# Products that nobody reads, in TensorE's planned idle time ahead of the first scores and past the last values

## What was changed

After the order is made, the plan goes over TensorE's list. For each pair of neighbouring steps it takes the planned gap between the end of the first (`until`) and the start of the second, less 0.4 us, and puts one product into each 0.33 us of it. It does so only where the second step is not between the first "exp" and the last "av". A product is 128x128 by 128x512 in bf16, written to bank 1 of `mb`, which nobody reads then. In the head the operands are zeros; in the tail they are the identity and a mask, after a wait for all the maxima.

```diff
+WARM_PE, WARM_SPARE = 0.33, 0.4
...
+    until: float = 0.0
...
+                order[e][-1][1].until = free[e]
...
+            order[e][-1][1].until = free[e]
         t += 0.05
+    begun = min(s for s, ev in order["pe"] if ev.kind == "exp")
+    ended = max(s for s, ev in order["pe"] if ev.kind == "av")
+    warmed = []
+    for (s, ev), (s_next, _) in zip(order["pe"], order["pe"][1:]):
+        warmed.append((s, ev))
+        n = int((s_next - ev.until - WARM_SPARE) / WARM_PE)
+        if n > 0 and not begun < s_next < ended:
+            warmed.append((ev.until, Event("warm", i=n, first=s < ended)))
+    order["pe"] = warmed + order["pe"][-1:]
...
-        if e.run is None and e.core is None:
+        if e.run is None and e.kind in prelude:
...
+            def keep_warm(e):
+
+                pe.wait_ge(pool_const, 1)
+                weights, moving = zeros[:, 0, 0:P], zeros.rearrange("p c t -> p (c t)")
+                if not e.first:
+                    pe.wait_ge(max_used, len([e for _, e in ORDER["dve"] if e.kind in ("max", "turn")]) + 2)
+                    weights, moving = identb[:], maskk_add[:, 0:2, :].rearrange("p t q -> p (t q)")
+                for _ in range(e.i):
+                    nc.tensor.matmul(mb[:, 1, :], weights, moving, start=True, stop=True)
...
-                    {"max": scores_for_maxima, ...}, chain_steps)
+                    {"warm": keep_warm, "max": scores_for_maxima, ...}, chain_steps)
```

More of the change, by code:

```diff
@@ L1340, in _ @@
             in_plan("pe", {"magnitude sums": sum_magnitudes, "ready": ready},
-                    {"max": scores_for_maxima, "turn": turn_maxima, "exp": scores, "av": value_sums}, chain_steps)
+                    {"warm": keep_warm, "max": scores_for_maxima, "turn": turn_maxima, "exp": scores, "av": value_sums}, chain_steps)
         @block.scalar
```

## The computation

```python
x = x + _L0_attn_ref(_layernorm(x), ...)             # linear attention, 16 heads, causal
x = x + _L0_xattn_ref(_layernorm(x), ctx, ctx, mask) # 16 heads, 512 keys, masked
x = x + _L0_ffn_ref(_layernorm(x), Wg, bg, We, be)   # top 2 of 8 experts
x = x + _L1_attn_ref(_layernorm(x), ...)             # 16 heads, causal window of 128
x = x + _L1_xattn_ref(_layernorm(x), ctx, ctx, ...)  # 8 heads, 512 keys, then norm, ffn, norm
x = x + _L1_ffn_ref(_layernorm(x), w_up, w_down)     # ternary weights, gelu
```

## The kernel as it stood

| | |
|---|---|
| time, median of 3 runs | 895.78 us (891.18 to 896.17) |
| the profiled execution, its own time | 894.7 us |
| its span | 892.9 us |
| TensorE busy (matmul) | 776.4 us, 87% |
| VectorE, ScalarE, GpSimd busy | 656.8, 479.7, 356.8 us |
| TensorE's granted clock, mean | 0.941 of full |
| chain that ended last | TensorE 60%, VectorE 14%, DMA 7% |

### Its profile

The page is one execution under the profiler, slowest core; times in us unless marked ns, Lnnn a source line. Parts: engine busy times, 40 slices in busy tenths (PEclk is TensorE's granted clock), DMA queues, the critical chain, the costliest instruction groups (busy, mean ns, idle before and its releaser), DMA issues.

```text
span 892.9 us, 18862 instructions
## 1 busy us (share of the span) xinstructions
PE 776.4 (87%) x6106; PEld 421.5 (47%) x6106; DVE 656.8 (74%) x2253; ACT 479.7 (54%) x998; POOL 356.8 (40%) x904
## 2 busy tenths in 40 slices
PE   1688599999999888978899999999999988968865
PEld 0346334443445545546465544555544544543444
DVE  6568767878888876867788888987898867557331
ACT  3423256564656456656556665467655754834623
POOL 8875102121234443445465322245333434443134
PEclk9779799999999899999999999999999998988967
DMA  9698903011304465534827422144325153054000
GB/s 297 142 184 202 167 9 58 9 51 33 80 21 102 104 137 107 114 59 81 182 67 137 102 51 56 38 101 95 82 59 98 48 112 78 12 120 69 2 0 12
DMA packets 123810, 77.70 MB, mean 87 GB/s; under 512 B 8184, under 2 KB 122048, under 8 KB 123584
## 3 DMA queue, kind: packets, MB, share of 16 engines
q1 hardware_dynamic: 123712, 76.50, 39.9%
HBM read 41.90 MB, written 32.90 MB: 84 GB/s over the span
## 4 chain that ended last, share of the span: by engine, by line
PE 60%; DVE 14%; DMA 7%; issue 6%; ACT 5%; POOL 5%; SPq 3%; DVEq 0%; POOLq 0%; ACTq 0%
PE ob L1297 10%; PE mb L1245 8%; PE eb L1273 5%; PE eb L1274 5%; PE side L1165 3%; PE side L1156 3%; PE side L1173 3%; DMA QP<-bounce 2%; PE eb L1277 2%; PE eb L1268 2%; DMA QW<-bounce 2%; PE side L1092 2%; PE eb L1270 2%; ACT probs L1481 2%; DVE junk L1758 2%
## 5 line engine op out<-in xcount | busy, mean ns | idle before, releaser
L1481 ACT ACTIVATE probs<-eb 128x512 f32<-128x512 f32 (+1 forms) x512 | 274.3, 568 | 197.4 <-PE eb L1274 103.4
L1758 DVE CUSTOM_DVE_ANT_0 junk<-mb,maskq_add 128x512 bf16<-128x512 f32 x256 | 169.5, 689 | 41.2 <-PE mb L1245 36.2
L1297 PE MATMUL ob<-probs,V 128*32 128x256 f32 (+1 forms) x2048 | 130.4, 372 | 2.2 <-ACT probs L1481 2.1
L1063 POOL TENSOR_SCALAR nm<-mx 128x8 bf16<-128x8 f32 x80 | 19.9, 248 | 238.5 <-DVE mx L1758 132.8
L1273 PE MATMUL eb<-maskk_add,identb 128*128 128x512 bf16 x256 | 98.1, 383 | 7.8 <-issue 6.4
L1766 DVE TENSOR_REDUCE mx<-mb 128x1 f32<-128x512 f32 x128 | 83.4, 686 | 28.1 <-PE mb L1245 26.6
L1245 PE MATMUL mb<-KS,QP 128*128 128x512 bf16 x256 | 91.1, 391 | 9.6 <-DVE mx L1758 6.3
L1274 PE MATMUL eb<-QP,KS 128*128 128x512 bf16 x256 | 97.8, 382 | 0.0
L967 POOL TENSOR_SCALAR rstd<-mv 128x2 f32<-128x2 f32 x64 | 16.6, 259 | 178.1 <-DVE mv L1544 176.9
L1297 PEld LDWEIGHTS ob<-probs,V 128*32 128x32 f32 x2048 | 54.6, 109 | 59.5 <-issue 30.4
L1245 PE MATMUL mb<-KS,QW 112*128 112x512 bf16 x128 | 49.3, 420 | 12.4 <-DVE mx L1766 8.0
(11 more groups left out here) (196 smaller groups left out, 1592.7 us busy)
## 6 DMA issues: line engine op xcount, KB each, us to landing
QP<-bounce SPq DMA_DIRECT2D x48, 256.0 KB, 5.6
KS<-bounce SPq DMA_DIRECT2D x32, 384.0 KB, 7.0
bounce<-scratch SPq DMA_DIRECT2D x48, 192.0 KB, 2.3
bounce<-scratch SPq DMA_DIRECT2D x64, 128.0 KB, 2.1
KS<-bounce SPq DMA_DIRECT2D x32, 192.0 KB, 4.2
bounce<-scratch SPq DMA_DIRECT2D x16, 384.0 KB, 2.6
bounce<-scratch SPq DMA_DIRECT2D x16, 256.0 KB, 3.0
bounce<-scratch SPq DMA_DIRECT2D x48, 64.0 KB, 1.8
```

Source lines behind the costliest of these rows:

```text
L1297: ins = nc.tensor.matmul(bank[32 * j:32 * j + 32, S - n:S], v_of(core, kt, 4 * g + j), pr[:, (j % 2) * n:(j % 2 + 1) * n], start=(first_ a ...
L1481: nc.scalar.activation(probs[:, u % PROBS, 0:n], eb[:, u % 2, 0:n], ACT.Exp, scale=SCALE[core.p]).then_inc(probs_by[1], 1)
L1758: ins = V_.tensor_tensor_reduce(junk[:, e.n % 2, :], bank, maskq_add[:, t, :], 1.0, NEG_EXP, ALU.add, ALU.max, mx[slot][:, t, h:h + 1])
```

## Timing with the edit

Change in run time: -0.41%.

| | before | changed |
|---|---|---|
| time, median of 22 runs each | 894.18 us (887.37 to 901.03) | 891.03 us (883.92 to 895.40) |
| ratio to before, 95% interval | 1 | 0.9959 (0.9939 to 0.9978) |
| the profiled execution, its own time | 894.7 us | 889.47 us |
| its span | 892.9 us | 887.7 us |
| mean granted clock of TensorE | 0.941 | 0.96 |

The change makes the kernel 0.41% faster, 3.7 us by the ratio.

The account below looks back on a forecast made before the run. Where the change acts, chains of small dependent steps were taken to bound the kernel, not one engine. 895.8 - 6.5 (tail) - 2 (head) + 0.5 (overruns) gave about 888 us, range 882.5 to 893.5.

Parts of the forecast that it names:

- 6.5 us for the tail: Tail: saving counted on the last sequence's steps at 2.4 GHz, since short gaps get no product and the clock may dip.
- 2 us for the head: Head, around the first scores: TensorE's shorter steps give perhaps 2 us that the rest of the kernel keeps.
- If they hold the clock: Tail: condition that the added products hold TensorE at 2.4 GHz; then its chain loses 7.8 us at most, 6.5 counted.
- part of the head's chain: Head: the chain there was said to run through GpSimd and the DMA of the stacks; TensorE still gives perhaps 2 us.
- The last down projection: Tail, second L1173 step: its sixteen products took 3.47 us and were to lose 1.5 us at 2.4 GHz.
- the 7.8 us: Tail: the most its chain could lose over the L1173, L1165 and small steps if the clock holds.
- 0.5 us of overruns: Head: some products overrunning their gaps at the low clock cost perhaps 0.5 us, added to the sum.
- at the full clock the products end before the next step is ready: Planned gaps: a product takes an estimated 0.25 us, the plan counts 0.33 us and leaves 0.4 us, so none overruns.
- The overrun of 1.5 us: Planned gaps at the low clock: products of some 0.5 us each overrun a 4 us gap by about 1.5 us.
- The way to a slower kernel: On the chain: clock stays low, some sixty products each overrun by 0.1 to 0.17 us, adding about 8 us: 904 us.

## Afterwards

### Why the prediction was right about the side and too high in size

The forecast was 888 us, faster by 7.8 us, most likely within 1%; measured were 891.03 us and 3.7 us by the ratio (0.9959, interval 0.9939 to 0.9978). The same kernel, measured twice more, came to 0.9937 (0.9905 to 0.9970) and 0.9983 (0.9958 to 1.0008). The mechanism was right: the tail is a chain of small steps at a low clock, and unread products can raise it. Two terms of the sum were mis-sized, 6.5 us for the tail and 2 us for the head.

**The main cause of the gain is the clock of the tail.** Before the change, TensorE's granted clock stood at 0.50 (1.2 GHz) between 855 and 870 us, and the last sequence's feed-forward steps took almost twice their time. With the tail's products alone the kernel was as fast as with the whole change (ratio 0.9958, 0.9932 to 0.9983), and its mean granted clock was 0.951 to 0.962 in 12 executions, against 0.936 to 0.951 in the 35 before beside them; with products of one column in place of 512, the same in number, the clock was at 0.50 again, the out projection took 3.78 us, and the tail from the last value sums to the end took 46.51 us against 45.44 before. So in this kernel the same instructions without their columns did not keep the clock up (mean 0.941 to 0.951 in 12 executions). The time of that kernel, 0.9978 (0.9949 to 1.0007), is too uncertain to say the same. The Trainium skill's page "TensorE: Matmul & The Clock Gate", in its section "What's actually happening", states that the throttled clock is the default and activity releases it; these traces agree, with 0.50 in the tail before and 1.00 in the tail of one trace with the products.

**"If they hold the clock": they do so only in part.** The prediction counted 6.5 us for the tail, on the condition that the products hold the clock. In three traces of the changed kernel the tail took 44.11, 43.93 and 43.99 us, only 1.3 to 1.5 us less than before; the clock fell to 0.50 each time, at the first steps of both feed-forward layers of the last sequence. In two executions with the same tail products and none in the head, the tail took 40.18 us with the clock at 1.00 throughout and 41.80 us with one fall. The mean of the five is 42.8 us, against 45.5 us for the three traces without tail products (45.44, 45.72, 45.21): 2.7 us, within the 2.0 to 5.5 us that the interval of the ratio allows. The three traces of the changed kernel by themselves show less than that; where the rest of its 3.7 us comes from, they do not show. What the runs point to is a detail of the plan: it counts 0.33 us for a product, and a product adds only 0.216 us (18 in 4.05 us, 11 in 2.54 us), so each planned gap is filled to about two thirds, and 1.5 to 1.7 us of idle time are left behind the products of the two longest gaps. Counted at 0.22 us, and without the head's products and those ahead of the last sequence's last two steps, the products filled these gaps to within 0.24 and 0.81 us; in both traces the clock stayed at 1.00 and the tail took 39.63 and 39.58 us. The kernel was 0.63% faster than before (0.9937, 0.9906 to 0.9967; again 0.9938, 0.9907 to 0.9970), but the changed kernel beside it came to 0.9937 once and 0.9983 once, so that the denser tail is the faster one is not shown. For the clock, two traces could be luck: at the change's density it held in two of seven. The mean clock speaks against luck, since it was never below 0.954 in 24 executions of the denser tail, and below it in four of the 12 with the change's products in the tail alone.

**The head's 2 us were not there.** With the head's products alone the ratio was 0.9997 (0.9972 to 1.0023). They raise the clock ahead of the first scores, but TensorE then waits 0.79 us for the DMA of the stacks, and the first scores start at 44.06 us against 43.75. The prediction had named this DMA as part of the head's chain, and should have drawn the consequence: a faster TensorE meets the same landing. The changed kernel's trace was 1.8 us ahead at the first output transposes (54.02 us against 55.82), but nothing shows this to be a gain of the products. The transposes came just as early, at 53.97 us, with no product in the head. They stood at 53.9 to 54.0 us in five of the seven traces without products of 512 columns in the head, and in four of the six with the change's products there; in the others, at 55.4 to 55.8 us. In the early ones the clock was back at 1.00 when the first context product started at about 47 us (1.08 to 1.10 us against 1.91 to 1.92), which is behind the first scores, where the change puts nothing.

**The last down projection was hardly on the path.** The prediction counted 1.5 us for the sixteen products that end the last feed-forward layer (3.47 us at the low clock). Beside them ScalarE squares (1.06 us) and GpSimd folds (2.0 us), and the sums of squares, TensorE's last step, come behind both. Before, the fold ended at 887.36 us and the projection at 887.65, so a faster projection alone could give 0.3 us. GpSimd's timeline before:

```profile
885.29 1.26 POOL L1048 TENSOR_TENSOR scratch<-scratch 128x512 f32<-128x512 f32 x1 [2.40 <-ACT scratch L1469]
886.63 0.73 POOL L1049 TENSOR_TENSOR scratch<-scratch 128x256 f32<-128x256 f32 x1
```

With the products ahead of these two steps left out and the clock at 1.00, TensorE did wait 1.19 us for the fold. By this alone at most 6.6 of the 7.8 us were to be had; the best tail gave 5.9.

**The cost was put in the wrong place.** The prediction put 0.5 us of overruns into the head and none into the tail. Its "at the full clock the products end before the next step is ready" is wrong for 16 of them, seven ahead of the last sequence's down projection and nine ahead of its sums of squares: the plan gives ScalarE's gelu 2.5 us and its square 2.4 us, and the trace shows 1.2 and 1.06. The products that fill this time that does not exist stood on the chain that ended last. In the three traces of the changed kernel the seven ran in part or wholly at the low clock and held up the start of the down projection by 1.5 to 1.6 us behind the end of the gelu, and the nine stood for 1.94 us between it and the sums of squares. Part of it hides behind the fold: in traces where the clock held, leaving the 16 out shortened the tail by 0.6 us (40.18 to 39.60). The overrun of 1.5 us that the prediction gave a 4 us gap at the low clock was also too long: its own figures give ten products and about 1 us, and at the 0.43 us measured for each it is about 0.5 us by estimate.

**The way to a slower kernel did not come.** It had the clock low in spite of the products, every product overrunning its slot, and 904 us. The clock was low in parts, and there, seven products took 3.19 us; but in the long gaps they started at the full clock and overran nothing.

### What to carry to other kernels

Products that nobody reads can hold TensorE's clock through a tail of dependent steps. They did so in both traces in which the long gaps were nearly filled, and in two of seven in which these were filled to two thirds; the gain was 0.2 to 0.6% of this kernel, and the two are not told apart by it. Size them by the measured time that one more product adds, here 0.216 us and not 0.33, and make sure that the next step is really later, by the trace and not by the plan. Ahead of a step that waits for a DMA they brought nothing. Before a saving on a long step is counted, look for the second arm that joins behind it, here ScalarE and GpSimd beside the down projection.

### What the runs showed of the hardware

The same list of products with the same gaps lost the clock in one execution and kept it in the next (tails of 39.60 and 42.04 us, 40.18 and 41.80 us), and in the three traces of the changed kernel it fell although no idle stretch of TensorE in the tail up to there was over 1.7 us. With half as many products it held across 2.83 us once. One trace of such a tail says little about the next execution; the two of the denser tail agreed to 0.05 us.

A product of 512 columns in bf16 added 0.216 us at the full clock and 0.43 us at the low one (one in 0.63 us, two in 1.06). The Trainium skill's page "TensorE: Matmul & The Clock Gate", in its section "Wait — 56ns, not 53.3ns?", gives 215.7 and 426.7 ns from start to start for this size; the traces agree, with the 0.216 and 0.43 us above.

The middle of the kernel, which no version touched, took between 789.6 and 796.4 us in these traces. That scatter is larger than what the change brings, and its cause stays open.
